# Attention: the causal mask as two products of 32-row tiles, one of them shared with the multiplicities' rows

### What does this kernel compute?

```python
# L0: three branches (segment 256, 512, 1024; every 1st, 2nd, 4th position), joined by their log-sum-exp
scores = jnp.einsum('bqhd,bkhd->bhqk', qd, kd) * D ** (-0.5)
mask = jnp.tril(jnp.ones((g, g), bool))
scores = jnp.where(mask, scores, -jnp.inf)
...
# L1
scores = jnp.einsum('blhd,bshd->bhls', q, k)
causal = jnp.triu(jnp.ones((L, S), dtype=bool), k=1)
scores = jnp.where(causal[None, None], -jnp.inf, scores)
attn = jax.nn.softmax(scores * scale, axis=-1)
```

### Which lines change?

The mask's product needed 64 rows, two keys to a row. It now needs 58: twelve rows hold three keys each, 46 hold two, with other powers of two. The first 32 rows are one product (`hide_q`, `hide_k`), the other 26 stand in rows 6 to 31 of a second (`rest_q`, `rest_k`), whose rows 0 to 5 are the multiplicities' in L0 and zero in L1 (`rest_count_k` or `rest_k`). Both products use four row tiles of 32 rows, one for each unit. L0 issues 8 products ahead of the scores as before, L1 8 instead of 4.

```diff
-    block, at = k % 64, np.arange(P)
-    mine = block[:, None] == at[None, :] // 2
-    hide_q = np.where(mine, np.where(at % 2 > 0, 2.0 ** -20, 2.0 ** 63)[None, :], 0.0)
-    hide_k = np.where(mine, np.where(at % 2 > 0, 2.0 ** -20, 0.0)[None, :], 0.0)
-    hide_k = np.where(block[:, None] < at[None, :] // 2, 2.0 ** 63, hide_k)
+    pairs, triples = 2 * 32 - 6 - 12, 12
+    of_three = (2.0 ** np.array([75, 24, -27]), np.array([0.0, 2.0 ** -51, 1.0]), 2.0 ** 51)
+    of_two = (2.0 ** np.array([63, -20]), np.array([0.0, 2.0 ** -20]), 2.0 ** 63)
+    hide_q, hide_k, begin = np.zeros((2, P, P)), np.zeros((2, P, P)), 0
+    for n, (rows, keys, later) in enumerate([of_three] * triples + [of_two] * pairs):
+        end = begin + len(rows)
+        for u in range(UNITS):
+            at = (n // 32, 32 * u + (n if n < 32 else n - 32 + 6))
+            hide_q[at][begin:end], hide_k[at][begin:end], hide_k[at][end:] = rows, keys, later
+        begin = end
...
+    counted = (k % 32 < 6)[:, None]
...
-        "hide_q": packed(hide_q),
-        "hide_k": packed(hide_k),
-        "count_q": packed(count_q),
-        "count_k": packed(count_k),
+        "hide_q": packed(hide_q[0]),
+        "hide_k": packed(hide_k[0]),
+        "rest_q": packed(np.where(counted, count_q, hide_q[1])),
+        "rest_k": packed(hide_k[1]),
+        "rest_count_k": packed(np.where(counted, count_k, hide_k[1])),
...
+    rest_k16 = S.rest_count_k16 if counted else S.rest_k16
...
                     wait(pe, exp_done, UP * p + UNITS * s)
-                    for u in range(UNITS):
-                        at = slice(64 * (u % 2), 64 * (u % 2) + 64)
-                        pe.matmul(score_bank[u], S.hide_q16[at, :],
-                                  S.hide_k16[at, :].unsqueeze(1).broadcast_to([64, UH, P]), start=True, stop=True)
+                    for q16, k16, start in ((S.hide_q16, S.hide_k16, True), (S.rest_q16, rest_k16, False)):
+                        for u in range(UNITS):
+                            at = slice(32 * u, 32 * u + 32)
+                            pe.matmul(score_bank[u], q16[at, :], k16[at, :].unsqueeze(1).broadcast_to([32, UH, P]),
+                                      start=start, stop=True, skip_group_check=not start)
                     if s == 0:
                         pe.wait_ge(halves_ready, p + 1)
                         pe.wait_ge(kT_ready, p + 1)
-                    if counted:
-                        for u in range(UNITS):
-                            at = slice(32 * u, 32 * u + 32)
-                            pe.matmul(score_bank[u], S.count_q16[at, :],
-                                      S.count_k16[at, :].unsqueeze(1).broadcast_to([32, UH, P]),
-                                      start=False, stop=True, skip_group_check=True)
```

More of the change, by code:

```diff
@@ L2099, in program @@
         S.ident, S.hidden, S.head_half, S.minus_half = c["ident"], c["hidden"], c["head_half"], c["minus_half"]
-        S.hide_q16, S.hide_k16, S.count_q16, S.count_k16, S.before16 = (
-            c[n].bitcast(BF16) for n in ("hide_q", "hide_k", "count_q", "count_k", "before"))
+        S.hide_q16, S.hide_k16, S.rest_q16, S.rest_k16, S.rest_count_k16, S.before16 = (
+            c[n].bitcast(BF16) for n in ("hide_q", "hide_k", "rest_q", "rest_k", "rest_count_k", "before"))
         S.region, S.token, S.tiles = c["region"], c["token"], c["tiles"]
```

### Where does the old version spend its time?

How to read it: one execution, slowest core, us unless ns; L and a number is a source line. 1 busy time by engine, 2 the same in 40 slices (tenths; PEclk the granted TensorE clock), 3 DMA queues, 4 the chain that set the end, 5 groups by cost and what they waited for, 6 DMA issues and landing times. The chain is left out here.

```text
span 3217.5 us, 85960 instructions
## 1 busy us (share of the span) xinstructions
PE 2992.2 (93%) x26992; PEld 2611.5 (81%) x26992; DVE 2399.8 (75%) x6465; ACT 1857.5 (58%) x6803; POOL 1479.9 (46%) x1682
## 2 busy tenths in 40 slices
PE   2999999959999999999699999999979999997978
PEld 2777777749999999998699999999967777775856
DVE  5888888856667776775677777777768888886644
ACT  2777777745555555555344444444457777776634
POOL 1454454436666666665322222222225455453555
PEclk9999999979999999999799999999989999999579
DMA  5000000010000000000100000000010000000244
GB/s 205 15 17 13 13 16 13 4 53 11 10 11 10 10 11 11 10 10 12 35 11 10 13 10 10 10 13 10 1 47 17 13 16 13 13 13 4 77 137 142
DMA packets 55912, 85.92 MB, mean 27 GB/s; under 512 B 6784, under 2 KB 42625, under 8 KB 55042
## 3 DMA queue, kind: packets, MB, share of 16 engines
q1 hardware_dynamic: 47204, 65.65, 6.7%
q0 software_dynamic: 6528, 16.92, 1.4%
q10 hardware_dynamic: 2080, 2.10, 0.2%
HBM read 57.21 MB, written 28.48 MB: 27 GB/s over the span
## 5 line engine op out<-in xcount | busy, mean ns | idle before, releaser
L538 ACT ACTIVATE L_probs<-bank,L_neg_max 128x128 f32<-128x128 f32 x2048 | 722.0, 390 | 262.9 <-DVE L_neg_max L615 262.9
L538 ACT ACTIVATION_READ_ACCUMULATOR L_probs<-bank,L_neg_max 128x1 f32 x2048 | 470.0, 229 | 0.0
L621 DVE COPY L_probsT<-bank 128x512 f32<-128x512 f32 x512 | 351.8, 687 | 123.4 <-PE bank L444 120.3
L1507 ACT ACTIVATE M_inter<-bank 128x512 f32<-128x512 f32 x256 | 153.3, 599 | 437.2 <-PE bank L69 384.5
L67 PE MATMUL bank<-W_hi,M_nT_hi 128*128 128x384 f32 x1024 | 368.7, 360 | 0.3 <-DVE M_qkv L1218 0.3
L615 DVE TENSOR_REDUCE L_neg_max<-bank 128x4 f32<-128x512 f32 x512 | 327.9, 681 | 29.1 <-PE bank L435 29.1
L68 PE MATMUL bank<-W_hi,M_nT_lo 128*128 128x384 f32 x1024 | 348.0, 340 | 0.0
L69 PE MATMUL bank<-W_lo,M_nT_hi 128*128 128x384 f32 x1024 | 347.2, 339 | 0.0
L444 PE MATMUL bank<-constants,L_probs 128*128 128x128 f32 x2048 | 330.7, 284 | 13.3 <-ACT L_probs L538 7.2
L1555 DVE TENSOR_TENSOR M_inter_lo<-M_inter,M_inter_hi 128x512 fp32r<-128x512 f32 x256 | 208.1, 813 | 173.8 <-ACT M_inter_hi L1508 163.1
L67 PE MATMUL bank<-W_hi,M_inter_hi 128*128 128x256 f32 x1024 | 290.3, 284 | 7.0 <-DVE M_inter_lo L1555 6.6
(11 more groups left out here) (309 smaller groups left out, 9394.5 us busy)
## 6 DMA issues: line engine op xcount, KB each, us to landing
L_ctx_in<-in_ctx SPq DMA_DIRECT2D x64, 256.0 KB, 2.6
M_tile<-M_sorted SPq DMA_DIRECT2D x72, 130.0 KB, 2.6
raw_weights<-in_weights SPq DMA_DIRECT2D x2, 4096.0 KB, 14.0
hs<-M_hs SPq DMA_DIRECT2D x64, 128.0 KB, 1.7
M_hs<-hs SPq DMA_DIRECT2D x32, 256.0 KB, 2.7
x_all<-in_x SPq DMA_DIRECT2D x6, 1024.0 KB, 8.2
M_sorted<-M_fill SPq DMA_DIRECT2D x16, 130.0 KB, 2.3
x_all<-in_x ACTq DMA_DIRECT2D x2, 1024.0 KB, 15.0
```

The lines of the kernel that those rows point to most:

```text
L538: last = act.activation(probs[:, k % 2, i, :], score_bank[u][:, i, :], ACT.Exp, bias=neg_max[:, u, i:i + 1], scale=-1.0, accum_out=sums[:, ...
L621: dve.tensor_copy(probsT[:, k % 2], pT_ps).then_inc(pT_ready, 1)
L1507: act.activation(inter[:, e % 2], up_bank[e % 2], ACT.Gelu).then_inc(M.inter_ready, 1)
```

### What were the times without the change?

| | us |
|---|---|
| time, median of 3 runs | 3219.37 |
| profiled execution, its own time | 3219.33 |
| span of the profile | 3217.5 |
| TensorE matmul busy | 2992.2 |
| TensorE weight load busy | 2611.5 |
| VectorE busy | 2399.8 |
| ScalarE busy | 1857.5 |
| GpSimd busy | 1479.9 |

### What did the forecast say?

TensorE was taken to bound both attention layers. Savings of 20 us in the first and 5 to 12 us in the second summed to 25 to 32 us; it took 24, giving 3195 us, range 3187 to 3207 us.

### What happened to the run time?

Faster: a run takes 1.1% less time than it did.

The changed kernel took 3184.79 us (median of 4 runs, 3181.73 to 3187.84) against 3218.93 us for the kernel before, timed on the same chip: a ratio of 0.9893, with a 95% interval of 0.9876 to 0.991. That is 34.1 us less. The profiled execution took 3181.73 us, with a span of 3179.9 us.

A forecast was written before the change was run, and what follows sets the result against it.

The forecast's parts named there:

- TensorE sets the time of both layers, and a shorter mask is passed on in full: Both attention layers: TensorE busy 557 of 600 and 525 of 550 us; a shorter mask shortens its path and the loop.
- In the first layer, two rounds of 32-row tiles instead of three rounds, 0.31 us less, 20 us: First layer's mask and multiplicities: 0.77 us falls to 2 x 0.23 = 0.46 us, in each of 64 groups.
- In the second layer, 0.08 us at the mask and perhaps 0.11 us at the scores, 5 to 12 us: Second layer: mask 0.54 to 0.46 us, scores perhaps from 1.17 towards 1.06 us; 0.08 to 0.19 us, 64 times.
- may be a change of tile height that only moves ahead of the mask: Second layer's mask: 0.11 of its 0.54 us may move rather than vanish, so 24 us was taken in all.
- the smaller sum: Both layers' gains with the second layer at its low end: 25 us less.
- The range: Whole kernel: 3187 to 3207 us around the forecast 3195 us.
- the larger sum: Both layers' gains with the second layer at its high end: 32 us less.
- The way to a slower kernel: 128-to-32-row change costs more than to 64, with the second layer's added 0.23 us round: 3232 us; chance of slower 0.04.
- No other work to grow into the gap: Both layers: a shorter mask shortens TensorE's path and the loop alike, with no other work filling the time saved.

### Why was the prediction wrong?

The main cause of the 34.1 us is that TensorE no longer goes from products of 64 rows to products of 32 rows in each group of scores, and in the first attention layer issues one round of products less. That is 0.321 us less in each of 64 groups of the first layer (20.2 us over the layer; 0.226 us a group are the round, about 0.1 us the change of height) and 0.206 us less in each of 64 groups of the second (12.5 us, all of it the change of height and the weight loads behind it). The prediction forecast faster, by a shorter mask on TensorE's path; its time, 3195 us with a range from 3187, lay above the measured 3184.79 us.

A layer works through pairs of sequences. Below, the half with v runs from the mask of a pair's first sequence to that of its second, and the half with k from there to the next pair's first mask; each is named after the projection that TensorE makes in it.

- *TensorE sets the time of both layers, and a shorter mask is passed on in full.* This held. The distance between masks fell by 0.314 us in the half with v and 0.340 us in the half with k in the first layer, and inside the layers TensorE was busy 98 to 99% of the time before and after; the 557 of 600 and 525 of 550 us that the prediction read are less only because those stretches reach past the layers. In the changed kernel a product added elsewhere on TensorE, outside the loop that leads from mask to mask, cost 0.13 us and lengthened the half with k by 0.13 and the one with v by 0.19 us.
- *In the first layer, two rounds of 32-row tiles instead of three rounds, 0.31 us less, 20 us.* This held: 0.321 us, 20.2 us.
- *In the second layer, 0.08 us at the mask and perhaps 0.11 us at the scores, 5 to 12 us.* The upper end held. The mask gave 0.093 us and the scores 0.113 us. With the 64-row mask put back in this layer alone, the layer took 574.0 instead of 561.4 us and the kernel 3198.75 us.
- *The step that failed: of a sum of 25 to 32 us it took 24, since part of the second layer's mask "may be a change of tile height that only moves ahead of the mask".* That left the second layer about 4 us, where it gave 12.5 us. (The 0.54 us are 0.10 us more than two rounds of 0.22 us, not 0.11, and 24 us lies below even the smaller sum.) The cost did not move. From the last product of 128 rows ahead to the first product of the mask it is 0.205 us at a pair's second mask, after as before; at its first mask it is 0.479 us (0.478 before), but there the mask waits for the last exponential. The cost belonged to the step from 64 to 32 rows: the weight loads of the 32-row products began only 0.54 us after those of the mask, 0.31 us after the second round of 64-row products had started, and where they were fp32 the scores lost another 0.11 us. With the same products of the kernel before in another order, the 64-row mask straight ahead of the fp32 scores in the first layer too, that layer took 595.1 instead of 581.4 us.
- *The range.* Its low end, 3187 us, was no more than the larger sum that the text itself had worked out (3219.4 less 32 is 3187.4), with no room below it; the measured runs lay between 3181.73 and 3187.84 us.
- *The way to a slower kernel, that the change from 128 to 32 rows costs more than that from 128 to 64, with a round added in the second layer.* It was not seen: the distance ahead of the mask is the same 0.205 us, and the second layer has two rounds after as before, in 0.442 instead of 0.535 us.

"No other work to grow into the gap" held for this change, and only just: with the second round of the mask left out in the second layer as well, which takes 0.216 us more from each group, the layer gave 4.4 us of 14, and the wait for the last exponential ahead of a pair's first mask grew from 0.21 to 0.33 us.

### What carries over to other kernels?

In this kernel a short product of few rows cost what stood around it as well: look at the start of the weight loads behind such a product, and count a pause there as part of its price. Products of one tile height in a row let the loads run ahead beside the products here, so splitting a 64-row product into two 32-row ones gained 0.206 us a group, with as many rounds as before, where 32-row products follow. Where a price depends on what follows, sum up both readings and let the range hold both.

### What did the runs show of the hardware?

- Four tiles of 32 rows by 512 bf16 columns start within 0.010 us of each other, and the next four 0.226 us after the first; two tiles of 64 rows also start 0.226 us before the next two. A round costs the same at either height, and with 32 rows it fills four banks where it fills two with 64. The Trainium skill, TensorE: Matmul & The Clock Gate, Measured speedup vs the span model, gives a speedup of 3.07 for four row tiles of this size. No run here has the four one after another to compare.
- In the kernel before, the second round of 64 rows took 0.31 us up to the 32-row products behind it, where a second round of 32 rows takes 0.216 us after the change. With the 32-row products of the multiplicities put ahead of the 64-row mask, their round took 0.327 us instead of 0.226 us: about 0.1 us per change in either direction.
- The 32 fp32 scores of 32 rows took 0.99 us up to the next work where their weight loads began 0.15 us or more ahead of the first score, and 1.08 to 1.10 us where these began 0.05 us ahead or with it.
- A bf16 product of 128 rows and 512 columns put ahead of an fp32 product cost only 0.13 us: the fp32 product's weight load, 0.20 us of its own, then started with it and ran beside it.
